# Two graph layers: the first graph's opening stage with x loaded tile by tile and its transposes placed around M0's blocks

### What is the reference?

```python
h = jnp.maximum(_layernorm(x, axis=-1), 0.0)
x = x + _L0_gnn_ref(h, adj, Wq, bq, Wk, bk, Wv, bv)
h = jnp.maximum(_layernorm(x, axis=-1), 0.0)
x = x + _L1_gnn_ref(h, adj, nodemask, Wqk, Wv1)

def _L0_gnn_ref(x, adj, Wq_w, Wq_b, Wk_w, Wk_b, Wv_w, Wv_b):
    query, keyt, value = x @ Wq_w.T + Wq_b, x @ Wk_w.T + Wk_b, x @ Wv_w.T + Wv_b
    weight = adj * jnp.exp(query @ keyt.T)
    return (weight / weight.sum(axis=2, keepdims=True)) @ value

def _L1_gnn_ref(X, adj, mask, Wqk, Wv):
    q, k = jnp.split(X @ Wqk, 2, axis=-1)
    w = inv_scale * mask * jnp.einsum('bid,bid->bi', q, adj @ (k * mask[:, :, None]))
    return jax.nn.softmax(w, axis=1)[:, :, None] * (X @ Wv)
```

### What was edited?

The four tiles of the first graph's x are four loads, tiles 0 and 2 on SyncE's queue, 1 and 3 on ScalarE's; the bias and mask columns become a small load of their own (cols), third on ScalarE's queue ahead of wk. The mean and variance come from one aggregation per tile instead of five small operations per half, and halves are taken in the order 0, 1. VectorE normalises tiles 0 and 2; ScalarE tiles 1 and 3, in two passes (subtract the mean, then scale). TensorE transposes half 0 ahead of M0's blocks and half 1 between them; each half has its own bank, and hTh and hTl are made half by half in columns rather than block by block. Two warm-up products that waited for the first variance are gone. The first projection takes M0's block 0 first and waits for block 1 only then. The later loads still wait for four row statistics.

```diff
         def _(sp):
-            sp.dma_start(x_in[0][:, X_PARTS[1]], x_rows[0][:, X_PARTS[1]]).then_inc(x_landed[0][1], DMA)
+            for half, t in (0, 0), (1, 2):
+                sp.dma_start(x_in[0][:, t], x_rows[0][:, t]).then_inc(x_landed[0][half], DMA)
             sp.wait_ge(const_ready, 3)
-            sp.dma_start(wq_sb[:], wq_cols).then_inc(wq_landed, DMA)
+            sp.dma_start(wq_sb[:], wq_bqs).then_inc(wq_landed, DMA)
             sp.wait_ge(stats1, T)
...
         ScalarE:
-            nc.scalar.dma_start(x_in[0][:, X_PARTS[0]], x_rows[0][:, X_PARTS[0]]).then_inc(x_landed[0][0], DMA)
+            for half, t in (0, 1), (1, 3):
+                nc.scalar.dma_start(x_in[0][:, t], x_rows[0][:, t]).then_inc(x_landed[0][half], DMA)
+            nc.scalar.dma_start(cols_sb[:], cols).then_inc(cols_landed, DMA)
             act.wait_ge(const_ready, 3)
             nc.scalar.dma_start(wk_sb[:], wk).then_inc(wk_landed, DMA)
-            normalise1(first, TILES1[3])
-            for k in range(KD):
-                act.wait_ge(m0_psum, k + 1)
-                nc.scalar.activation(M0h[:, k], ps[:, BANK_M0 + k, 0:D], ACT.Identity).then_inc(m0h_ready, 1)
-            hT_high(first, 0)
-            hT_high(first, 1)
+            def centre_first(t, half):
+                act.wait_ge(x_landed[0][half], 2 * DMA)
+                act.wait_ge(neg_mean1_ready, half + 1)
+                nc.scalar.activation(xn[:, t], x_in[0][:, t], ACT.Identity, bias=neg_mean1[:, t:t + 1]
+                                     ).then_inc(xc_ready, 1)
+            def scale_first(t, half):
+                act.wait_ge(rstd1_half, half + 1)
+                act.wait_ge(xc_ready, half + 1)
+                nc.scalar.activation(xn[:, t], xn[:, t], ACT.Copy, scale=rstd1[:, t:t + 1]).then_inc(xn_by_act, 1)
+            centre_first(1, 0)
+            scale_first(1, 0)
+            hT_high_half(0)
+            centre_first(3, 1)
+            scale_first(3, 1)
+            m0_high(0)
+            hT_high_half(1)
+            m0_high(1)
...
         VectorE:
+            def mean_variance1(t):
+                dve.wait_ge(stats1, t + 1)
+                nc.vector.bn_aggr(mean_var1[:, t], st1[:, t]).then_inc(mean_var1_ready, 1)
+            def shifted_moments1(half):
+                tiles = X_PARTS[half]
+                dve.wait_ge(mean_var1_ready, 2 * half + 2)
+                nc.vector.tensor_scalar(ve1[:, tiles], mean_var1[:, tiles, 1], LN_EPS, None, ALU.add
+                                        ).then_inc(var1_half, 1)
+                nc.vector.tensor_scalar(neg_mean1[:, tiles], mean_var1[:, tiles, 0], -1.0, None, ALU.mult
+                                        ).then_inc(neg_mean1_ready, 1)
...
+            stats(first, 0); stats(first, 1)
+            mean_variance1(0); mean_variance1(1)
+            shifted_moments1(0)
+            dve.wait_ge(x_landed[0][1], 2 * DMA)
+            stats(first, 2); stats(first, 3)
+            dve.wait_ge(cols_landed, DMA)
+            (the two bqbk operations)
+            normalise_first(0)
+            mean_variance1(2); mean_variance1(3)
+            shifted_moments1(1)
+            normalise_first(2)
+            hT_low_half(0)
+            m0_low(0)
+            hT_low_half(1)
+            m0_low(1)
...
         TensorE:
             warm_up(WARM_UPS)
-            pe.wait_ge(var1_half, 1)
-            warm_up(LATE_WARM_UPS)
+            pe.wait_ge(bqbk_ready, 2)
+            nc.tensor.matmul(ps[:, BANK_BIAS, KD:KD + 1], ones[:], bqbk_col[:], start=True, stop=True)
+            transpose_first_half(0)
+            pe.wait_ge(cols_landed, DMA)
             pe.wait_ge(wq_landed, DMA)
             score_bias(0)
             pe.wait_ge(wk_landed, DMA)
-            for k in range(KD):
-                accumulate(ps[:, BANK_M0 + k, 0:D + 1], ...).then_inc(m0_psum, 1)
-            transpose_first_h()
-            score_bias(1)
-            (bqbk product)
-            pe.wait_ge(m0_ready, KD)
-            project_s(first)
+            m0_block(0)
+            transpose_first_half(1)
+            m0_block(1)
+            score_bias(1).then_inc(bias_psum, 1)
+            def project_first_s():
+                pe.wait_ge(hTh_ready, 2)
+                for q in range(KD):
+                    pe.wait_ge(m0_ready, q + 1)
+                    for k in range(KD):
+                        accumulate(ps[:, bank + k], [(M0h[:, q, cols], hh[:, q]), (M0l[:, q, cols], hh[:, q])],
+                                   begins=q == 0, ends=False)
+                pe.wait_ge(hTl_ready, 2)
+                for k in range(KD):
+                    accumulate(ps[:, bank + k], [(M0h[:, q, cols], hl[:, q]) for q in range(KD)], begins=False
+                               ).then_inc(sT_psum, 1)
+            project_first_s()
```

More of the change, by code:

```diff
@@ L27, in count, with graph_layers_kernel @@
         return self.number * per + k
-def graph_layers_kernel(nc, x, adj, adjT, nodemask, wq_cols, wk, wvT, bv, wqkT, wv1, out):
+def graph_layers_kernel(nc, x, adj, adjT, nodemask, cols, wq_bqs, wk, wvT, bv, wqkT, wv1, out):
     B, N, D = x.shape
@@ L34, in graph_layers_kernel @@
     VC = D + 2
-    C_BK = KD * (D + 1)
-    C_MASK = C_BK + KD
+    C_BQ, C_BK, C_MASK = 0, KD, 2 * KD
     INV_SCALE = 1.0 / float(D) ** 0.5
-    WARM_UPS, LATE_WARM_UPS = 13, 2
-    assert T == 4 and KD == 2 and B == 2 and wq_cols.shape[1] == C_MASK + B * T
+    WARM_UPS = 13
+    assert T == 4 and KD == 2 and B == 2 and cols.shape[1] == C_MASK + B * T and wq_bqs.shape[1] == KD * (D + 1)
     x_rows = x.rearrange("b (p t) d -> b p t d", p=P)
@@ L69, in graph_layers_kernel @@
         m1_psum_rows = ps[:, BANK_M1, :].rearrange("p (k d) -> p k d", k=KD)
+        hT_half = [ps[:, BANK_TR + half, :].rearrange("p (k i) -> p k i", k=KD) for half in range(2)]
         def small(n, col, width):
@@ L83, in graph_layers_kernel @@
         ident, ones, neg_half = sb("ident", [P, P]), sb("ones", [P, P]), sb("neg_half", [P, T])
-        wk_sb, wq_sb = sb("wk_sb", [P, KD * D]), sb("wq_sb", [P, C_MASK + B * T])
+        wk_sb, wq_sb = sb("wk_sb", [P, KD * D]), sb("wq_sb", [P, KD * (D + 1)])
+        cols_sb = sb("cols_sb", [P, C_MASK + B * T])
         wk_rows = wk_sb[:].rearrange("p (k d) -> p k d", k=KD)
-        wq_bq = wq_sb[:, 0:C_BK].rearrange("p (k d) -> p k d", k=KD)
-        bk_col, mask_col = wq_sb[:, C_BK:C_MASK], wq_sb[:, C_MASK:C_MASK + B * T]
+        wq_bq = wq_sb[:].rearrange("p (k d) -> p k d", k=KD)
+        bq_col, bk_col = cols_sb[:, C_BQ:C_BQ + KD], cols_sb[:, C_BK:C_BK + KD]
+        mask_col = cols_sb[:, C_MASK:C_MASK + B * T]
         mask_scaled = sb("mask_scaled", [P, B, T])
@@ L120, in graph_layers_kernel @@
         rstd1, rstd2 = sb("rstd1", [P, T]), sb("rstd2", [P, T])
-        mean1 = sb("mean1", [P, T])
+        mean_var1, neg_mean1 = sb("mean_var1", [P, T, 2]), sb("neg_mean1", [P, T])
         nmr1, nmr2 = sb("nmr1", [P, T]), sb("nmr2", [P, T])
@@ L134, in graph_layers_kernel @@
         mask_landed = [sem(f"mask_landed{i}") for i in range(B)]
+        cols_landed = sem("cols_landed")
         wq_landed, wk_landed, wqk_landed = sem("wq_landed"), sem("wk_landed"), sem("wqk_landed")
@@ L148, in graph_layers_kernel @@
         var1_half, rstd1_half = sem("var1_half"), sem("rstd1_half")
-        rstd1_ready, nmr1_ready, mean1_ready = sem("rstd1_ready"), sem("nmr1_ready"), sem("mean1_ready")
+        rstd1_ready, nmr1_ready = sem("rstd1_ready"), sem("nmr1_ready")
+        mean_var1_ready = sem("mean_var1_ready")
+        neg_mean1_ready, xc_ready = sem("neg_mean1_ready"), sem("xc_ready")
         xn_by_dve, xn_by_act, xbv_ready = sem("xn_by_dve"), sem("xn_by_act"), sem("xbv_ready")
@@ L169, in graph_layers_kernel @@
         y_by_pool, y_by_dve, stored = sem("y_by_pool"), sem("y_by_dve"), sem("stored")
-        X_PARTS, HALVES, TILES1 = (slice(0, 2), slice(2, 4)), (1, 0), (2, 3, 0, 1)
-        DVE_XN1 = T - 1
+        X_PARTS = slice(0, 2), slice(2, 4)
+        HALF_COLS = slice(0, 2 * P), slice(2 * P, 4 * P)
+        DVE_XN1 = T // 2
         ACT_XN2 = T // 2
@@ L244, in _ @@
                                     pattern=[[-1, P]], channel_multiplier=1).then_inc(const_ready, 1)
-            for half, part in enumerate(HALVES):
-                power_half(half, X_PARTS[part])
+            for half, tiles in enumerate(X_PARTS):
+                power_half(half, tiles)
             power(ve1, rstd1, var1, 1, rstd1_ready)
@@ L265, in _, with normalise1_second @@
         def _(act):
-            def normalise1(n, t):
-                act.wait_ge(nmr1_ready, n.count(1, 1))
-                nc.scalar.activation(xn[:, t], x_in[n.number][:, t], ACT.Identity, bias=nmr1[:, t:t + 1],
+            def normalise1_second(t):
+                act.wait_ge(nmr1_ready, 1)
+                nc.scalar.activation(xn[:, t], x_in[1][:, t], ACT.Identity, bias=nmr1[:, t:t + 1],
                                      scale=rstd1[:, t:t + 1]).then_inc(xn_by_act, 1)
```

(132 more changed lines are left out.)

### What does the profiler show before the change?

One profiled execution on the slowest core, in us unless ns is written; L12 is line 12 of the kernel. 1 busy time (PEld: TensorE's weight loads), 2 busy tenths in 40 slices (PEclk: granted clock), 3 DMA queues, 4 the chain that ended last, 5 costly groups with the idle time before them and its releaser, 6 DMA issues.

```text
span 76.5 us, 1223 instructions; the slowest of 8 cores (75.5 to 76.5 us)
## 1 busy us (share of the span) xinstructions
PE 72.1 (94%) x432; PEld 63.7 (83%) x432; DVE 57.0 (74%) x171; ACT 32.3 (42%) x62; POOL 23.8 (31%) x27
## 2 busy tenths in 40 slices
PE   4999999999899999999999999999999999999950
PEld 4997888996588899999978889998888788899940
DVE  0039869679899936999886999498988978984460
ACT  0600284658999709002569885000055051405400
POOL 4003400050299200000589999400600000126400
PEclk9999999999999999999999999999999999999999
DMA  0693089897899999900000000000000000000563
GB/s 0 194 218 140 4 242 278 285 358 142 74 152 341 293 366 412 402 21 9 0 0 0 4 0 0 0 0 0 0 0 9 0 0 0 0 4 0 206 224 118
DMA packets 3174, 8.60 MB, mean 112 GB/s; under 512 B 352, under 2 KB 992, under 8 KB 2784
## 3 DMA queue, kind: packets, MB, share of 16 engines
q1 hardware_dynamic: 2880, 8.00, 35.6%
q10 hardware_dynamic: 288, 0.52, 2.5%
HBM read 7.48 MB, written 1.05 MB: 111 GB/s over the span
## 4 chain that ended last, share of the span: by engine, by line
PE 69%; issue 10%; DMA 6%; DVE 4%; ACT 4%; POOL 2%; POOLq 0%
PE ps L674 65%; DMA x_in<-x 6%; PE ps L681 4%; ACT xn L268 3%; DVE st L395 2%; POOL rstd L216 1%; ACT vh L289 1%; POOL rstd L220 1%; DVE x L664 1%; DVE ve L408 0%; DVE mom L400 0%; DVE mom L405 0%; DVE nmr L422 0%; PE ps L846 0%; PE ps L842 0%
## 5 line engine op out<-in xcount | busy, mean ns | idle before, releaser
L216 POOL TENSOR_TENSOR rstd<-ve,neg_half 128x4 f32<-128x4 f32 x3 | 3.5, 1179 | 24.1 <-DVE ve L408 24.1
L232 POOL TENSOR_TENSOR adj_in<-adj_in,mask_all 128x512 f32<-128x512 f32 x8 | 10.1, 1297 | 1.0 <-DVE xn L428 1.0
L674 PE MATMUL ps<-vl,Ph 128*128 128x256 f32 x32 | 7.9, 281 | 0.0
L674 PE MATMUL ps<-vh,Ph 128*128 128x258 f32 x32 | 7.9, 282 | 0.0
L851 PE MATMUL ps<-ones 128*128 128x128 f32 x30 | 6.2, 391 | 1.1 <-POOL ones L239 1.0
L237 POOL TENSOR_TENSOR x<-sv,x 128x256 f32<-128x256 f32 x4 | 3.0, 744 | 13.6 <-ACT sv L320 13.5
L851 PEld LDWEIGHTS ps<-ones 128*128 128x128 f32 x30 | 5.8, 298 | 1.3 <-POOL ones L239 1.0
L395 DVE BATCH_NORM_STATS2 st<-x_in 128x6 f32<-128x256 f32 x8 | 2.9, 416 | 4.8 <-DMA x_in<-x 4.8
L674 PE MATMUL ps<-hTh,sTh 128*128 128x512 f32 x16 | 6.5, 405 | 0.0
L466 DVE TENSOR_TENSOR ps<-ps,adjT_in 128x512 f32<-128x512 f32 x8 | 5.4, 694 | 1.3 <-ACT ps L294 1.3
L674 PE MATMUL ps<-hTl,sTh 128*128 128x512 f32 x16 | 6.3, 396 | 0.0
(11 more groups left out here) (149 smaller groups left out, 201.6 us busy)
## 6 DMA issues: line engine op xcount, KB each, us to landing
adj_in<-adj SPq DMA_DIRECT2D x2, 1024.0 KB, 17.9
adjT_in<-adjT SPq DMA_DIRECT2D x2, 512.0 KB, 9.7
adjT_in<-adjT SPq DMA_DIRECT2D x1, 1024.0 KB, 18.1
x_in<-x SPq DMA_DIRECT2D x1, 512.0 KB, 6.4
wqkT_sb<-wqkT SPq DMA_DIRECT2D x1, 512.0 KB, 7.4
mask_all<-nodemask SPq DMA_DIRECT2D x2, 256.0 KB, 15.6
out<-x SPq DMA_DIRECT2D x2, 256.0 KB, 2.4
out<-x SPq DMA_DIRECT2D x4, 128.0 KB, 2.0
```

The costliest lines, as they stand in the source:

```text
L216: nc.gpsimd.tensor_tensor(rstd[:], ve[:], neg_half[:], ALU.pow).then_inc(rstd_sem, 1)
L232: nc.gpsimd.tensor_tensor(adj_t, adj_t, mask_all[n.number][:], ALU.mult).then_inc(adjm_ready, 1)
L674: mm = nc.tensor.matmul(out_ap, stationary, moving, start=begins and i == 0, stop=ends and i == len(pairs) - 1)
```

### How fast was the old version?

| what | us |
|---|---|
| three runs | 78.91, 78.38, 78.13 (median 78.38) |
| profiled execution, its own time | 78.31 |
| span of its slowest core (core 4) | 76.5 |
| spans of the eight cores | 75.5 to 76.5 |
| TensorE busy in the span | 72.1 (94%) |
| VectorE, ScalarE, GpSimd busy | 57.0, 32.3, 23.8 |
| first and second power (rstd) on GpSimd, durations | 0.71, 0.89 |

### What was expected?

TensorE, busy 94% of the span, was taken as the bound. Savings of 0.4 us at the projection's start plus 0.28 and 0.2 us in later waits, about 0.9 us, gave 77.5 us, range 76.8 to 78.5.

### What happened to the run time?

Change in run time: +4.8%.

| | before | after |
|---|---|---|
| device time, median of 6 runs each, us | 78.57 (78.13 to 78.91) | 82.83 (82.0 to 83.67) |
| ratio after/before | | 1.0483, 95% interval 1.042 to 1.0546 |
| span of the slowest core in the profiled execution, us | 76.5 (core 4) | 80.9 (core 3) |
| spans of the eight cores, us | 75.5 to 76.5 | 77.0 to 80.9 |
| first projection starts, eight cores, us | 10.84 to 11.46 | 11.71 to 16.05 |

Ratios leave out executions in which a die or a core was slowed far beyond the others (three of the seven after, at 82.92 to 83.67 us), so they differ a little from the quotients of the medians given beside them.

A forecast was written before the change was run, and what follows sets the result against it.

The forecast's parts named there:

- VectorE normalises tile 0 after the bias columns, to 6.8: Opening stage: after rstd of half 0 at 6.0 us, VectorE handles the bias columns and finishes normalising tile 0 at 6.8.
- Statistics, aggregation and the power give rstd of half 0 at 6.0: Opening stage: half 0 lands at 4.0 us; statistics 0.75, aggregation 0.4 and power 0.71 give its rstd at 6.0.
- the 10.9 us of the sum: Forecast start of the first projection, after M0's second block at 10.6 us and the bias product; before, 11.31 us.
- which the sum had at 5.2 us: Forecast landing of x's half 1, still at 5.2 us, while half 0 was estimated at 4.0.
- the 0.4 us: Saving forecast at the start: the first projection begins at 10.9 us instead of 11.31.
- The two later waits (0.28 and 0.2 us): TensorE waits after the projection's start, expected to go: 0.28 before the second graph's transposes, most of 0.2 before sTl's weight load.
- the 0.9 us of the sum: Total forecast gain: 0.4 us at the projection's start plus 0.28 and 0.2 us from two later TensorE waits.
- The rest is bound by TensorE and keeps it: Everything beyond the projection's start and the two later waits was taken as TensorE-bound, with its time unchanged.
- The strongest way to the other side: Opening stage: wk lands a microsecond later, M0's second block ends near 12 us, time 79.0 us; slower overall had chance 0.11.

### Why was the prediction wrong?

The forecast was 77.5 us, 1.1% below the 78.38 us known then. It was measured as 4.8% slower (82.83 us beside 78.57). The main cause is a new wait: the opening stage now waits for a separate 6 KB load of bias columns, queued behind x, and TensorE, idle meanwhile, then ran at half its clock on seven of eight cores. With only the users of those columns moved behind the normalisation, the kernel took 79.06 us beside 77.94 (ratio 1.0126), so that wait with its consequences is at least 3.5 of the 4.8 points. It is more, because that kernel lost its 1.3 points to something else, an instruction fetch among the last stores, which cost the slowest core of the measured kernel only about 0.4 us.

1. **The step that failed: "VectorE normalises tile 0 after the bias columns, to 6.8".** It charged the columns with the time of two small operations and took their landing as free. On the slowest core they were in use at 8.49 us, 2.83 us after VectorE was ready, and on the eight cores at 7.06 to 8.49 us. The profile before had the price: on its slowest core wq and wk, also queued behind x, took 5.6 and 5.8 us to land. A load of 6 KB in that place took 6.8 us, as long as 256 KB.

2. **The clock was left out.** The forecast had TensorE at full rate throughout, although the change removes the two products that bridged the wait for the first variance. After 2.67 us idle the granted clock of the slowest core fell from 1.0 to 0.50 (2.4 to 1.2 GHz) from about 9 us to 16 us, and from the bqbk product to the projection it took 7.0 us; core 4, idle 0.98 us and never below 1.0, took 4.1. The Trainium skill, "TensorE: Matmul & The Clock Gate", section "Part 1: The HAM clock gate (the "warmup" mystery)", says that the clock is halved by default and released by activity; the trace agrees, with 0.50 in the stretches after the idle one. Ten more warm-up products, to keep TensorE busy through the wait, brought the clock to 0.989 to 1.0, the latest projection of the eight cores from 16.05 to 13.10 us and the ratio from 1.048 to 1.029. So the clock is at least 1.9 of the 4.8 points, at least because the added products themselves held the start up on some cores and the instruction fetch cost that kernel more. On the slowest core of the measured kernel the clock is the larger part: of the 4.8 us by which its projection came later than before, 2.9 are the half clock (7.0 against 4.1 us from the bqbk product on) and 1.9 the wait.

3. **"Statistics, aggregation and the power give rstd of half 0 at 6.0" held, but ScalarE was not ready for it.** rstd came at 5.7 us. ScalarE's table load of 1.28 us sat at 2.08 us before, in idle time; now it starts at about 5.0 us, as soon as the first mean is there: in the new kernel it stands behind a wait of the first activation. The Trainium skill, "ScalarE: Activation LUTs", section "Step-by-step: what each stage is for", says that the compiler places the load right before the activation that needs it. The traces agree: nothing of ScalarE's stands between the two, neither before (load at 2.08 us, activation at 9.14) nor after (5.10 and 6.39 us). Behind the wait for the columns this was hidden. With the columns used late it shows, and the projection starts at 11.2 to 11.7 us. With the table loaded early as well, it started at 10.73 to 11.09 us on four cores, which is about the 10.9 us of the sum. On three others x's second half, which the sum had at 5.2 us and which VectorE takes ahead of normalising tile 0, was in use only at 6.12 to 6.88 us; there the projection started at 11.37 to 13.45, the last on a core that lost its clock. So the 0.4 us were real in part of the cores and not to be had by the slowest.

4. **The two later waits (0.28 and 0.2 us) were read from one core.** From first projection to second transposes core 4 took 9.26 us, six of the other cores 8.56 to 8.71 and one 8.77; after, all take 8.56 to 8.66. The waits did go, but the time is that of the slowest core, and the next ones stood only 0.5 us below core 4 in that execution. With the columns used late and six tiny fills added on VectorE (point 5), the whole change measured 0.9998 (0.9977 to 1.0019) where no core lost its clock: the 0.9 us of the sum came to nothing.

5. **"The rest is bound by TensorE and keeps it" held up to the last matmul and not behind it.** Projection to last matmul stayed 61.6 us. The change took six instructions from VectorE's stream (171 to 165 as the profile counts them), and VectorE's last instruction fetch, before between 66 and 69 us, moved to where the last stores are. With the columns used late it came between 72 and 73 us, took 1.7 to 2.2 us on its transfer engine in place of 0.3 to 0.5, and one store's issue took 1.74 us instead of 0.33; six tiny fills on VectorE took that away, and the ratio went from 1.0126 to 0.9998. In the measured kernel it cost each core differently: where the fetch took 0.3 us (core 0) the issues of the six final stores took 4.44 us, on core 3 (0.8 us) 4.79, and on core 4 (1.5 us) 5.20, before 4.41 to 4.43.

6. **The strongest way to the other side** was to be wk landing a microsecond late, at 79.0 us. wk did land later (on core 3 at 8.95 us, 6.8 us after an issue at 2.15, before at 7.2), but M0's blocks waited for the columns, not for it: the first began at 11.04 us. So a chance of 0.11 for slower rested on a path that did not decide. The forecast asked what the new load would delay, and not who would wait for it.

What stays open: how much of the columns' 6.8 us is their place in the queue and how much their rows of 48 bytes. Put ahead of x they landed in 3 us but held x back by 1 to 3 us and the kernel took 82.64 us beside 78.00. Between x and wk they cost nothing that shows: with them back in wq's load, and used late, the ratio was 1.0161 (1.012 to 1.0202) beside 1.0126 (1.010 to 1.0151).

### What carries over to other kernels?

A small load is not a fast load: price it by the landing of its neighbours in the queue, and ask first which in-order engine has its wait ahead of work that needs nothing from it. Where a wait for data leaves TensorE idle in a stage that sets the start of a dense stream, price the half clock behind it as a risk beside the wait: on the slowest core here it cost more than the wait, and on some cores it did not come. Read a gain from the core that would be slowest after the change, not only from the one that is slowest now.

### What did the hardware show that was not expected?

An instruction fetch can sit on the path. VectorE's last fetch (8 KB, one packet) cost nothing that shows between 66 and 69 us; in the middle of the final stores it took up to 2.2 us and one of SyncE's issues took 1.74 us. Moving it is worth 1.3% (ratio 1.0126 against 0.9998), 1.0 us. Six tiny fills at the other end of the kernel moved it back. The Trainium skill, "Runtime: NRT & Kernel Launch", section "Instruction fetch mechanics", says that crossing a block boundary is mostly hidden; the trace agrees for the fetch ahead of the stores and not for the one among them.

A short wait can cost the clock: in one execution of the measured kernel, idle stretches of TensorE of 1.48 to 2.67 us were followed by a granted clock of 0.50 on seven cores, and 0.98 us on the eighth was not. But the length of the wait alone does not decide it. With the columns used late a core idled 2.03 us and kept its clock at 1.0, and with the columns loaded first two cores idled 2.79 and 3.08 us and kept it too. What decides it is not shown. How long the half clock lasted differed more than the idle stretches did: core 1, idle 1.48 us, started its projection 2.7 us later than before, core 3, idle 2.67 us, 4.8 us later.
